# Moving the ALiBi attention's input norms and biases into the stage before it, and issuing its scores in pairs

## The edit

The norms of the attention's four input tiles (`zstat`, `z`), their transposes (`zT`) and the bias matmuls (`bias`) become parts of stage 1's last layer. GpSimd's spreading of the padded weights becomes four parts of an early step there, and its load moves forward to step 4. The splits of the second layer's weights in stage 2 become parts `a_split`. A part `a_s` now issues two heads' scores. All tables have new numbers.

```diff
-    TPS: ([0.000000, 17.595176, 35.218835, 52.527906, ... 366.826380, 384.409139, 401.928601], {
+    TPS: ([0.000000, 17.085265, 34.599182, 51.946137, ... 364.121717, 381.449134, 398.919145], {
-        ("gate", 0): {"PE": 68.712485, "ACT": 67.095470},
-        ("lin", 0): {"PE": 71.543347, "DVE": 65.051331},
-        ("out", 0): {"PE": 74.766068, "DVE": 68.315437},
+        ("gate", 0): {"PE": 72.357746, "ACT": 69.398333},
+        ("lin", 0): {"PE": 75.616677, "DVE": 65.557928},
+        ("out", 0): {"PE": 78.210472, "DVE": 67.042480},
+        ("zstat", 0): {"DVE": 68.846917, "POOL": 78.344918},
+        ("z", 0): {"DVE": 75.699232},
+        ("zT", 0): {"PE": 87.147688, "ACT": 134.219068},
...
+        ("zT", 1): {"PE": 124.657084, "ACT": 134.298160},
...
+        ("z", 3): {"DVE": 138.510290},
+        ("zT", 3): {"PE": 141.544390, "ACT": 148.594123},
+        ("bias", 0): {"PE": 127.007346, "DVE": 124.534827},
+        ("spread", 0): {"POOL": 32.337319},
...
@@ stage 2, GpSimd, ahead of its list
-                for c in range(T):
-                    cols = slice(c * WSTAGE, (c + 1) * WSTAGE)
-                    pool.wait_ge(w1_staged[c % 2], 16 * (c // 2 + 1))
-                    nc.gpsimd.tensor_copy(w_high[:, 1, cols], wstage_1[:, c % 2, :]).then_inc(w_high_ready, 1)
-                    pool.wait_ge(w_high_ready, c + 1)
-                    nc.gpsimd.tensor_tensor(w_low[:, 1, cols], wstage_1[:, c % 2, :], w_high[:, 1, cols],
-                                            ALU.subtract).then_inc(w_split, 1)
@@ GpSimd, in its list
+                elif part == "spread" and g == T + 2:
+                    pool.wait_ge(pad_loaded, al.N_LOAD)
+                    al.spread(nc.gpsimd, k).then_inc(pad_spread, 1)
-                elif part == "a_ln":
+                elif part == "a_ln" or part == "zstat" and g == T * LAST:
                     pool.wait_ge(zn["ve_ready"], k + 1)
                     nc.gpsimd.tensor_tensor(zn["rstd"][:], zn["ve"][:], minus_half[:],
                                             ALU.pow).then_inc(zn["rstd_ready"], 1)
+                elif part == "a_split":
...
@@ ScalarE
             if not first:
-                act.wait_ge(zT_ps, 1)
-                nc.scalar.activation(zT, FB[:, :], ACT.Copy).then_inc(zT_ready, 1)
-                act.wait_ge(bias_ready, 1)
                 project(0)
...
+                elif part == "zT" and g == T * LAST:
+                    act.wait_ge(zT_ps, k + 1)
+                    nc.scalar.activation(al.zT[:, P * k:P * (k + 1)], QKV[k % 2][:, 0:P], ACT.Copy).then_inc(zT_ready, 1)
@@ VectorE
+                elif part == "bias" and g == T * LAST:
+                    dve.wait_ge(bt_ps, 1)
+                    nc.vector.tensor_copy(al.bpad[:], S[0][:, 0:2 * al.GR].rearrange("p (n c) -> p n c", n=2))
+                    nc.vector.tensor_tensor(al.bqs[:], S[0][:, 0:al.GR], al.qscale[:], ALU.mult)
-                elif part == "a_ln":
-                    dve.wait_ge(a_done, k + 1)
+                elif part == "a_ln" or part == "zstat" and g == T * LAST:
+                    dve.wait_ge(x_done if first else a_done, k + 1)
@@ TensorE, ahead of stage 2's list
-                pe.wait_ge(one_ready, 1)
-                for n in range(2):
-                    for c in range(GR):
-                        last = nc.tensor.matmul(O[:, n * GR + c:n * GR + c + 1],
-                                                al.bwide[:, n, c, :, :, :].rearrange("p j r d -> p (j r d)"), one[:],
-                                                start=True, stop=True)
-                last.then_inc(bt_ps, 1)
-                for n in range(TPS):
-                    pe.wait_ge(ln["h_ready"], n + 1)
-                    last = nc.tensor.transpose(FB[:, P * n:P * (n + 1)], h[:, n, :], ident)
-                last.then_inc(zT_ps, 1)
-                pe.wait_ge(zT_ready, 1)
                 project(0)
@@ TensorE, in its list
+                elif part == "bias" and g == T * LAST:
+                    pe.wait_ge(pad_spread, 4)
+                    pe.wait_ge(s_free, PAIRS * T * DEPTH)
...
+                elif part == "zT" and g == T * LAST:
+                    pe.wait_ge(zn["z_ready"], k + 1)
+                    pe.wait_ge(v_ready[1 - k % 2], T * DEPTH)
+                    need(pe, zT_ready, k - 1)
+                    nc.tensor.transpose(QKV[k % 2][:, 0:P], h[:, k, :], ident).then_inc(zT_ps, 1)
                 elif part == "a_s":
-                    qt, head = divmod(k, H2)
-                    c, r = head // 4, 32 * (head % 4)
+                    qt, pair = divmod(k, H2 // 2)
+                    c = pair // 2
                     if qt == 0:
                         pe.wait_ge(qk_ready, 2 * c + 2)
-                    need(pe, sc_ready, score_before(k) + 1)
-                    nc.tensor.matmul(score_bank(k)[:, :], a_qT[r:r + 32, c, P * qt:P * (qt + 1)],
-                                     a_kT[r:r + 32, c, :], start=True, stop=True).then_inc(as_ps, 1)
+                    need(pe, sc_ready, score_before(2 * k + 1) + 1)
+                    for u in (2 * k, 2 * k + 1):
+                        r = 32 * (u % 4)
+                        nc.tensor.matmul(score_bank(u)[:, :], a_qT[r:r + 32, c, P * qt:P * (qt + 1)],
+                                         a_kT[r:r + 32, c, :], start=True, stop=True).then_inc(as_ps, 1)
```

More of the change, by code:

```diff
@@ L191 @@
[L191 to L259, removed]
@@ new lines @@
+    TPS: ([0.000000, 17.085265, 34.599182, 51.946137, 69.207346, 86.577705, 103.963083, 121.312248, 138.648041,
+         155.921980, 173.253563, 190.441365, 207.919161, 225.268545, 242.587481, 260.102435, 277.451196,
+         294.943408, 312.217097, 329.548671, 346.743816, 364.121717, 381.449134, 398.919145], {
+        ("in", 0): {"PE": 10.573391, "ACT": 7.293286, "DVE": 0.000000},
+        ("qkv", 0): {"PE": 11.293954, "ACT": 10.172049},
+        ("rotate", 0): {"DVE": 4.553284, "POOL": 18.703331},
+        ("squares", 0): {"DVE": 5.523312},
+        ("qkv", 1): {"PE": 11.531365, "ACT": 11.264485},
+        ("rotate", 1): {"DVE": 6.939296, "POOL": 22.930870},
+        ("squares", 1): {"DVE": 9.154964},
+        ("norm", 0): {"DVE": 15.638653, "ACT": 25.846004},
+        ("newton", 0): {"DVE": 18.118587},
+        ("kn", 0): {"POOL": 33.254404},
+        ("qkv", 2): {"PE": 15.564782, "ACT": 13.704905},
+        ("rotate", 2): {"DVE": 10.192894, "POOL": 25.957992},
+        ("squares", 2): {"DVE": 12.895451},
+        ("qkv", 3): {"PE": 18.051538, "ACT": 15.310871},
+        ("rotate", 3): {"DVE": 11.868748, "POOL": 32.302203},
+        ("squares", 3): {"DVE": 13.132148},
+        ("kn", 1): {"POOL": 34.436524},
+        ("qkv", 4): {"PE": 23.187597, "ACT": 19.241007},
+        ("qkv", 5): {"PE": 25.227429, "DVE": 14.674290},
+        ("rot", 0): {"PE": 31.016101, "ACT": 29.234496},
+        ("rot", 1): {"PE": 33.869508, "ACT": 31.430729},
+        ("rot", 2): {"PE": 39.238714, "ACT": 35.681554},
+        ("rot", 3): {"PE": 43.053867, "ACT": 40.117297},
+        ("s", 0): {"PE": 35.638140, "DVE": 29.173508},
+        ("exp", 0): {"ACT": 39.818205},
+        ("s", 1): {"PE": 45.731096, "DVE": 31.681503},
+        ("exp", 1): {"ACT": 41.789749},
+        ("rden", 0): {"DVE": 36.929308},
+        ("nrm", 0): {"POOL": 51.486320},
+        ("s", 2): {"DVE": 32.145787},
+        ("exp", 2): {"ACT": 43.967614},
+        ("s", 3): {"DVE": 34.239594},
+        ("exp", 3): {"ACT": 44.094572},
+        ("rden", 1): {"DVE": 45.894128},
+        ("nrm", 1): {"POOL": 51.969241},
+        ("s", 4): {"DVE": 36.215067},
+        ("exp", 4): {"ACT": 45.272192},
+        ("s", 5): {"DVE": 36.912296},
+        ("exp", 5): {"ACT": 45.832499},
+        ("nrm", 2): {"POOL": 59.269630},
+        ("s", 6): {"DVE": 38.994713},
+        ("exp", 6): {"ACT": 48.529802},
+        ("s", 7): {"DVE": 43.588404},
+        ("exp", 7): {"ACT": 49.515913},
+        ("nrm", 3): {"POOL": 59.825196},
+        ("pt", 0): {"PE": 49.596064, "ACT": 46.971686},
+        ("pv", 0): {"PE": 54.789399},
+        ("pt", 1): {"PE": 51.417184, "ACT": 49.419443},
+        ("pv", 1): {"PE": 62.290793},
+        ("ot", 0): {"DVE": 47.038373},
+        ("pt", 2): {"PE": 56.495143, "ACT": 52.920778},
+        ("pt", 3): {"PE": 58.765724, "ACT": 56.474210},
+        ("ot", 1): {"DVE": 52.198220},
+        ("wo", 0): {"PE": 65.342868, "DVE": 57.006266},
+        ("shift", 0): {"PE": 68.252073, "POOL": 71.076306},
+        ("stats", 0): {"DVE": 59.536887, "POOL": 72.657116},
+        ("xn", 0): {"DVE": 61.667798},
+        ("xnT", 0): {"PE": 70.974369, "ACT": 68.264182},
+        ("gate", 0): {"PE": 72.357746, "ACT": 69.398333},
+        ("gelu_table", 0): {"ACT": 68.907262},
+        ("exp_table", 0): {"ACT": 73.144757},
+        ("lin", 0): {"PE": 75.616677, "DVE": 65.557928},
+        ("out", 0): {"PE": 78.210472, "DVE": 67.042480},
+        ("split", 0): {"POOL": 8.961128},
+        ("tables", 0): {"POOL": 32.285491},
```

(163 more changed lines are left out.)

243 lines of the change are left out of this document (80 added, 163 removed), and 29 rows, old and new, of the table ALIBI.

## What the kernel has to compute

```python
def L0_attn_ref(x, W_qkv, b_qkv, W_proj, b_proj):
    q, k, v = split_heads(x @ W_qkv + b_qkv)            # 16 heads of 8
    alibi = jnp.minimum(idx[None, :] - idx[:, None], 0)
    scores = q @ k.T * 8 ** -0.5 + slopes[:, None, None] * alibi
    return (softmax(scores) @ v).reshape(B, T, C) @ W_proj + b_proj

def ffn_ref(x, ...):                                    # DEPTH = 6
    for i in range(DEPTH):
        x = attn_layer(shift_tokens(x), Wqkv[i], q_scale[i], k_scale[i], Wo[i]) + x
        x = ffn_layer(shift_tokens(x), ln_g[i], ln_b[i], W1[i], b1[i], W2[i], b2[i]) + x
    return x

x = x + 0.5 * ffn_ref(layernorm(x), ...)
x = x + L0_attn_ref(layernorm(x), ...)
x = x + 0.5 * ffn_ref(layernorm(x), ...)
```

## Where the time went without the edit

| what | number |
|---|---|
| profiled execution, its time | 908.51 us |
| its span on the slowest core | 906.7 us |
| busy PE, DVE, ACT, POOL | 91%, 87%, 88%, 70% |
| 425 to 430 us, last steps of stage 1: PE / DVE busy of 5 us | 4.73 / 2.83 us |
| 455 to 460 us, its end: PE / DVE busy, granted clock | 3.08 / 0.86 us, 0.50 |
| 500 to 505 us, attention: PE / DVE / ACT busy of 5 us | 5.00 / 4.30 / 4.60 us |
| 505 to 510 us | 5.00 / 4.57 / 4.03 us |
| first instruction of stage 2 | 462.36 us |
| norm of its first tile, stats to normed rows | 462.77 to 464.73 us |
| GpSimd's spreading of the padded weights, end of stage 1 | 452.44 to 456.2 us |

### Its profile

How to read it: one execution, slowest core, us unless ns; L and a number is a source line. 1 busy time by engine, 2 the same in 40 slices (tenths; PEclk the granted TensorE clock), 3 DMA queues, 4 the chain that set the end, 5 groups by cost and what they waited for, 6 DMA issues and landing times.

```text
span 906.7 us, 28586 instructions; the slowest of 8 cores (900.7 to 906.7 us)
## 1 busy us (share of the span) xinstructions
PE 828.2 (91%) x9905; PEld 685.4 (76%) x9905; DVE 788.6 (87%) x2952; ACT 797.3 (88%) x2527; POOL 630.3 (70%) x701
## 2 busy tenths in 40 slices
PE   2799999999999999999778998998999999999985
PEld 1588888888888888888655666777877877777774
DVE  6899999999999999997348899898989999989972
ACT  3599999999999999999547878999999999999983
POOL 3888888888888888785245016877888778875550
PEclk9999999999999999999858999999999999999997
DMA  8622332333343333322040005223225332241110
GB/s 214 148 60 55 99 81 78 96 77 85 73 97 89 75 84 99 73 65 55 1 132 26 2 2 163 70 60 106 57 60 136 87 101 62 60 98 54 37 35 6
DMA packets 52969, 69.30 MB, mean 76 GB/s; under 512 B 17117, under 2 KB 37338, under 8 KB 52826
## 3 DMA queue, kind: packets, MB, share of 16 engines
q1 hardware_dynamic: 52826, 67.47, 29.0%
HBM read 35.79 MB, written 0.20 MB: 40 GB/s over the span
## 4 chain that ended last, share of the span: by engine, by line
PE 18%; DVE 14%; ACT 10%; issue 6%; POOL 2%; DVEq 0%; ACTq 0%; POOLq 0%
DVE f_pr L1060 3%; PE f_psQ L1220 3%; ACT L943 2%; DVE f_ss L1042 2%; PE f_psO L1267 2%; PE f_psTA L1230 2%; PE f_psS L1243 2%; DVE f_qk L1029 1%; ACT f_gate L949 1%; ACT f_pr L902 1%; PE f_psTP L1329 1%; PE f_psS L1319 1%; DVE f_swap L1033 1%; PE f_psF L1345 1%; PE f_psTP L1254 1%
## 5 line engine op out<-in xcount | busy, mean ns | idle before, releaser
L902 ACT ACTIVATE f_pr<-f_pr,f_mn 128x96 f32<-128x96 f32 x672 | 244.2, 367 | 2.9 <-DVE f_mn L1060 2.8
L783 POOL TENSOR_TENSOR f_qk<-f_qk,f_swap 128x512 f32<-128x512 f32 x168 | 215.0, 1280 | 37.8 <-DVE f_swap L1033 37.8
L793 POOL TENSOR_TENSOR f_pr<-f_pr,f_rden 128x384 f32<-128x384 f32 x168 | 136.2, 827 | 63.1 <-DVE f_rden L1066 63.1
L1060 DVE CUSTOM_DVE_ANT_0 f_pr<-f_psS,mask,f_norms 128x96 f32<-128x96 f32 x672 | 175.7, 309 | 1.5 <-PE f_psS L1243 0.8
L1220 PE MATMUL f_psQ<-w_high,f_xs_high 128*128 128x512 f32 x252 | 121.2, 481 | 12.2 <-DVE f_xs_high L1005 6.2
L902 ACT ACTIVATION_READ_ACCUMULATOR f_pr<-f_pr,f_mn 128x1 f32 x672 | 129.5, 193 | 0.0
L789 POOL TENSOR_TENSOR f_qk<-f_qk,f_norms 128x512 f32<-128x512 f32 x84 | 87.5, 1042 | 57.6 <-DVE f_norms L1053 57.4
L1254 PE MATMUL f_psTP<-eye,f_pr 128*96 128x128 f32 x672 | 104.5, 279 | 15.0 <-ACT f_prT L909 11.5
L1029 DVE TENSOR_TENSOR f_qk<-f_psQ,f_tabs 128x512 f32<-128x512 f32 x168 | 113.2, 674 | 3.0 <-ACT f_sq L875 2.8
L1033 DVE TENSOR_TENSOR f_swap<-f_psQ,f_tabs 128x512 f32<-128x512 f32 x168 | 114.3, 680 | 0.0
L1042 DVE TENSOR_REDUCE f_ss<-f_sq 128x8 f32<-128x512 f32 x168 | 113.1, 677 | 0.0
(11 more groups left out here) (172 smaller groups left out, 1847.4 us busy)
## 6 DMA issues: line engine op xcount, KB each, us to landing
f_v_half<-f_v SPq DMA_DIRECT2D x42, 384.0 KB, 5.1
f_v_half<-f_v SPq DMA_DIRECT2D x42, 256.0 KB, 3.7
f_wstage<-in_L_ffn_Wqkv SPq DMA_DIRECT2D x24, 384.0 KB, 5.3
f_wo<-in_L_ffn_Wo SPq DMA_DIRECT2D x12, 512.0 KB, 5.6
f_wstage<-in_L_ffn_Wqkv SPq DMA_DIRECT2D x12, 512.0 KB, 6.0
f_w<-in_L_ffn_W SPq DMA_DIRECT2D x12, 341.0 KB
f_v_half<-f_v SPq DMA_DIRECT2D x30, 128.0 KB, 2.5
f_qk<-in_L_ffn_Wqkv SPq DMA_DIRECT2D x6, 256.0 KB, 8.0
```

What stands on the lines that cost most here:

```text
L783: nc.gpsimd.tensor_tensor(chunk, chunk, swap[:, k % 2, :], ALU.add).then_inc(rot_ready, 1)
L793: nc.gpsimd.tensor_tensor(group, group, rden[:, 4 * k:4 * k + 4].unsqueeze(2).broadcast_to([P, 4, KEYS]), ALU.mult).then_inc(p_ready, 1)
L902: last = nc.scalar.activation(pr[:, hd, :], pr[:, hd, :], ACT.Exp, scale=-1.0, bias=mn[:, hd:hd + 1], accum_out=row_sum[:, hd:hd + 1])
L1060: last = nc.vector.tensor_tensor_reduce(pr[:, hd, :], S[e][:, k % SU * KEYS:(k % SU + 1) * KEYS], const["mask"][:, int(t == 0), :], norms[ ...
```

## Measured

Change in run time: -0.37%.

The changed kernel takes 908.05 us (median of 20 runs), the kernel before 911.75 us (20 runs on the same chips). The ratio is 0.9963, with a 95% interval of 0.9945 to 0.9981: 0.37% faster, some 3.4 us. In some executions of either kernel the cores of one die run at a lower clock and take some per cent longer; the medians are of all executions, the ratios compare the others alone. The forecast was 907 us, within 1%.

What follows compares the result with a forecast made beforehand. The prediction saw no single bound, but stressed the seam between stages and 55 us of ALiBi attention with TensorE saturated. Its sum was 912.7 - 0 (seam) - 3 (scores) - 2 (tables and splits) = 907.7, so 907 us, range 896 to 918 us.

Steps and rivals of the forecast that it cites:

- seam 0: Between the stages: 2.5 us saved up to the first projection, 2.6 us lost as bias matmuls delay lin; about zero.
- score pairs -3: Attention scores: pairing saves 9 TensorE slots of 0.42 us, 33 less 24 over 48 heads, 3.8 us; 3 us taken.
- tables and weight splits -2 us: Whole order: new tables and GpSimd's weight splits spread over it, not ahead of it; 2 us less, wide spread, unpriced.
- The strongest way to the other side: Scores: pairs await both empty banks, VectorE waits 24 x 0.4 us, tail delayed; about 922 us; slower by over 1%: 0.12.

## Review

### Why the prediction was right, and what in it was wrong

The forecast was 907 us (907.7 by its sum), 0.6% less than before, and the kernel got 0.37% faster (ratio 0.9963): direction and range were right. The sum behind it (seam 0, score pairs -3, tables and weight splits -2 us) was right in one of its three terms, and its total came out near by luck: larger gains and larger losses than it had stood against each other. "The scores" below are the time from the first to the last score matmul, 63.9 us before and 56.4 us after in the mean of the eight cores; a step is one tile of one layer.

**The main cause.** GpSimd's three weight splits no longer run beside the first scores. Of the parts of the change that were tried alone, this is the only one that made the kernel faster: moved in the kernel before, with nothing else, the splits give 908.44 us and a ratio of 0.9964, and put back in front in the changed kernel they bring it to 1.0006. Before, each operation of VectorE with two SBUF inputs that forms the attention's kT and qT took 1.79 us in the mean beside a split, against 0.67 us with GpSimd idle, and TensorE waited up to 2.8 us for them. Its granted clock was also at 0.50 for 6.8 us on seven of eight cores, and on none with the splits moved; on three of the seven that can follow from the wait, on four it began 3 us or more ahead of the first operation held up by a split, and why is open. The core without this interval still took 62.8 us for the scores, where the mean with the splits moved alone was 60.5 us.

The score pairs are a second gain of about the same size in the new order (with one head at a time again, the changed kernel is at 1.0023). The rest of the change takes most of the two back: with pairs and splits both undone, the ratio is 1.0107. The norms and transposes moved ahead of the seam were not run alone.

**The seam between the stages would give about zero: right, in both parts.** The forecast was 2.5 us saved from the last x to the first projection and 2.6 us lost because the bias matmuls stand between the last gate and lin. Measured: 6.96 to 4.24 us, 2.7 saved, and the last step 2.75 us longer. With only the bias moved behind the last out matmuls, the last step was 2.7 us shorter, the seam 1.2 us longer and the ratio 0.9934. The sort keys of the table told this before any run: where a part stands in an engine's list is as much a cost as its duration.

**The pairs would give 3 us, by 9 slots of 0.42 us: mis-sized.** The mechanism held: TensorE's busy time in the scores fell from 60.0 to 52.5 us against single scores in the same order. But the stretch changed by 8.1 us (64.5 to 56.4 us). One reason is the count of slots: the forecast took 33 before and 24 with pairs. The traces have 35 or 36 before, 38 with single scores in the new order and 23 with pairs (scores that start within 0.15 us of one another are one slot). The other is the comparison: those single scores stood at halfway places, and in the old order, which was made for single scores, they took 60.5 us with the splits moved, only 4.1 us more than the pairs in the new one. So the size of the term lies between about 4 and 8 us, depending on the order it is held against.

The strongest way to the other side that the forecast named was that a pair must wait for both banks. Something of the kind is real: in the old order pairs alone made the scores 12.0 us longer (75.9 us), with VectorE waiting 13.1 us for scores on core 0, and the kernel took 922.77 us. The forecast had given that case about 922 us, by 24 waits of 0.4 us; there were 10 of up to 2.8 us, so that the figure agrees is chance. In the changed kernel this cost did not appear, and the issuing of a pair is the same code there; only the keys around it differ.

**Tables and splits would give 2 us, priced by no row: wrong as a step.** The splits had rows: the trace of the kernel before shows, from 480 to 492 us on core 0, a kT operation of 2.80 us beside a split and TensorE waiting 2.75 us behind it. In the scores their place was worth 3.4 us in the old order and 6.7 us in the new. For the tables no row gave a price, and they turned out as three terms that together lose some 4 us: steps 28 to 39 got 3.2 us shorter (225.4 us; 2.5 us of it came with the new keys alone), steps 1 to 20 got 1 to 2 us longer, and the stretch from the last score to the end of step 27 got 5.9 us longer, which the forecast did not have at all.

**Where most of the scores' 7.5 us went.** The 5.9 us lie in the first steps behind the attention. On core 0, ScalarE is busy for all but 0.06 us from 600 to 608 us, TensorE waits 1.99 us for the gate's activation behind it, and then its granted clock falls to the lower level:

```profile
596.00:600.00 4.00, 3.26 (x31) 2.71 (x32) 3.92 (x23) 3.30 (x11) 2.13 (x3) 1.00 0.83 207
600.00:604.00 4.00, 2.62 (x42) 1.83 (x38) 3.97 (x16) 3.98 (x22) 3.92 (x3) 1.00 0.32 121
604.00:608.00 4.00, 1.37 (x10) 1.12 (x10) 1.15 (x7) 3.96 (x7) 3.39 (x5) 0.92 0.00 0
608.00:612.00 4.00, 3.58 (x15) 3.06 (x15) 3.02 (x13) 3.33 (x14) 1.89 (x3) 0.50 0.02 6
612.00:616.00 4.00, 4.00 (x40) 3.54 (x40) 2.86 (x6) 0.94 (x4) 2.89 (x4) 0.50 0.00 0
```

The columns are the stretch, its length, busy PE, PEld, DVE, ACT and POOL, granted clock, DMA. The changed kernel, the one with the bias moved and the one with single scores have the same order behind the last score. On their 24 profiled cores the stretch takes 103.6 to 105.5 us with 3.4 us at half clock, 106.7 to 109.3 us with 10.2 us and 107.8 to 108.8 us with 13.7 us, some 0.4 us for each us; the kernel before has 0 to 3.4 us at half clock there and takes 101.3 us. By that estimate some 2 us is the order itself and about 4 us the clock. That is read from traces: no run repaired the gap, and six of the 24 cores have time at half clock there without a wait of this size behind the gate, so this split stays argued and not shown.

### What to carry to other kernels

Before pricing a moved GpSimd operation at zero because its engine is idle, look at what VectorE runs beside it: an operation with two SBUF inputs took 1.8 us in the mean and up to 2.8 us instead of 0.61 or 0.75 us, one that reads PSUM was untouched, and TensorE waited in turn. When each engine has a fixed order, its keys are one set: the new keys for steps 28 on, put in alone, gave their 2.5 us and lost 24 us in the two steps ahead of them, and score pairs alone lost 12 us that did not appear with the new keys. A small net result is worth taking apart by stretches, since here gains of 7.5, 3.2 and 2.7 us stood against losses of 5.9, 2.5 and 2.3 us, and the last of these came from the place of one part, the bias matmuls.

### What was unexpected of the hardware

- A VectorE operation held up beside a GpSimd split ended at a fixed distance from the end of an instruction of the split, 0.55 us for kT and 0.41 us for qT, in all 18 cases before, so its duration depends on when it began.
- A gap in TensorE's work can be paid twice. In the scores before, TensorE on core 0 was busy 3.15 of 6 us and then had the lower clock for 6.8 us; behind the attention after, 1.37 of 4 us, and then 10.2 us of it. But four cores got the lower clock in the scores ahead of any such wait, and one core waited 2.71 us and kept the higher clock.
- Sixteen matmuls of one column, the bias, took 3.57 us at the lower clock wherever they stood, as long as two projections of 512 and 384 columns (2.08 and 1.49 us).
- Two scores on different rows of the array take 0.43 us of TensorE's sequence, one takes 0.42 us; issued in pairs they still made the scores 12.0 us longer in the order that was not made for it.
